# First states of a gated graph network: the two f16 parts added on GpSimd in place of VectorE

**Trace summary.** One profiled execution on the slowest core, in us unless ns is written; L12 is line 12 of the kernel. 1 busy time (PEld: TensorE's weight loads), 2 busy tenths in 40 slices (PEclk: granted clock), 3 DMA queues, 4 the chain that ended last, 5 costly groups with the idle time before them and its releaser, 6 DMA issues.

```text
span 1470.7 us, 20051 instructions
## 1 busy us (share of the span) xinstructions
PE 1442.9 (98%) x7015; PEld 673.0 (46%) x7015; DVE 1232.7 (84%) x1717; ACT 936.1 (64%) x1448; POOL 205.8 (14%) x369
## 2 busy tenths in 40 slices
PE   5999999999999999999999999999999999999999
PEld 3653444444444444444444444444444444444444
DVE  7989788888789888898778988889778888887778
ACT  4656666667568566776567666676665865556654
POOL 2440012400230004040203000422021100000000
PEclk9999999999999999999999999999999999999999
DMA  7213423371633333463522343346263232333323
GB/s 218 30 33 64 91 51 87 60 95 31 79 76 58 82 58 64 123 76 65 62 59 57 61 94 68 81 85 86 40 79 87 45 64 51 57 88 65 65 58 86
DMA packets 333155, 105.83 MB, mean 72 GB/s; under 512 B 310400, under 2 KB 327680, under 8 KB 333056
## 3 DMA queue, kind: packets, MB, share of 16 engines
q1 hardware_dynamic: 314816, 95.49, 32.0%
q0 software_dynamic: 16512, 8.39, 5.5%
q10 hardware_dynamic: 1728, 0.66, 0.2%
HBM read 13.24 MB, written 8.39 MB: 15 GB/s over the span
## 4 chain that ended last, share of the span: by engine, by line
PE 90%; DVE 6%; ACT 2%; issue 1%; DMA 1%; ACTq 0%; SPq 0%; DVEq 0%
PE ps_a L676 30%; PE ps_c L676 15%; PE ps_b L676 7%; PE ps_u L760 7%; PE ps_u L764 7%; PE ps_u L762 7%; PE ps_v L760 4%; PE ps_v L762 4%; PE ps_v L764 4%; PE ps_a L714 1%; PE ps_b L714 1%; PE ps_c L714 1%; DVE rh L1429 1%; DVE rh L1425 1%; DVE h_lo L1436 1%
## 5 line engine op out<-in xcount | busy, mean ns | idle before, releaser
L676 PE MATMUL ps_a<-t_hi,nx_hi 128*128 128x512 f16 x576 | 218.3, 379 | 1.3 <-ACT rh L1026 1.3
L676 PE MATMUL ps_a<-t_lo,nx_hi 128*128 128x512 f16 x576 | 218.3, 379 | 0.0
L676 PE MATMUL ps_a<-t_hi,nx_lo 128*128 128x512 f16 x576 | 218.3, 379 | 0.0
L1044 ACT ACTIVATE rh<-ps_v,bias,w_inv 128x512 f32<-128x512 f32 x160 | 123.9, 778 | 84.4 <-PE ps_v L764 84.4
L1040 ACT ACTIVATE m_hi<-rh 128x512 f16<-128x512 f32 x138 | 86.4, 628 | 112.0 <-DVE rh L1412 111.6
L1464 DVE TENSOR_TENSOR rh<-rh,area 128x512 f32<-128x512 f32 x160 | 109.7, 696 | 54.3 <-ACT rh L1049 50.7
L1026 ACT ACTIVATE rh<-ps_a 128x512 f32<-128x512 f32 x138 | 81.4, 590 | 109.0 <-PE ps_a L676 100.8
L1049 ACT ACTIVATE rh<-ps_u,bias,w_inv 128x512 f32<-128x512 f32 x160 | 120.1, 773 | 20.7 <-PE ps_u L764 19.0
L1057 ACT ACTIVATE area<-ps_u,bias,w_inv 128x512 f32<-128x512 f32 x160 | 122.0, 771 | 16.9 <-PE ps_u L764 16.9
L1425 DVE SCALAR_TENSOR_TENSOR rh<-rh,area 128x1024 f32<-128x1024 f32 x78 | 95.4, 1223 | 43.9 <-ACT rh L1044 43.5
L1468 DVE TENSOR_TENSOR rh_lo<-rh,rh_hi 128x512 f16<-128x512 f32 x160 | 109.9, 688 | 20.1 <-ACT rh_hi L1062 17.8
(11 more groups left out here) (245 smaller groups left out, 3147.0 us busy)
## 6 DMA issues: line engine op xcount, KB each, us to landing
xr<-in_x_dram SPq DMA_DIRECT2D x6, 1024.0 KB, 5.1
xr<-b_rows POOLq DMA_DIRECT2D x6, 1024.0 KB, 14.4
out_dram<-xr SPq DMA_DIRECT2D x5, 1024.0 KB, 4.2
area<-in_adj_dram SPq DMA_DIRECT2D x8, 512.0 KB, 8.4
nx_hi<-s SPq DMA_TRANSPOSE x128, 2.4
nx_lo<-s SPq DMA_TRANSPOSE x128, 2.5
area<-in_x_dram SPq DMA_DIRECT2D x2, 1024.0 KB, 5.4
area<-b_rows POOLq DMA_DIRECT2D x2, 1024.0 KB, 13.9
```

The lines of the kernel that those rows point to most:

```text
L676: last = nc.tensor.matmul(o[:, :], a[:, PLACE[k], j, :], b[:, k, j, :], start=(opens and j == 0 and n == 0), stop=(j == HB - 1 and n == 2) ...
L1044: nc.scalar.activation(cand[:, q, :], V_BANK[q][:, :], ACT.Tanh, bias=bias[:, BV:BV + 1], scale=w_inv[:, CAND:CAND + 1]).then_inc(cand_rea ...
```

**Timings so far.**

| | before |
|---|---|
| time, median of 3 runs | 1473.32 us |
| profiled execution | 1472.45 us, span 1470.7 us |
| TensorE (PE) busy | 1442.9 us, 98% |
| VectorE (DVE) busy | 1232.7 us, 84% |
| ScalarE (ACT) busy | 936.1 us, 64% |
| GpSimd (POOL) busy | 205.8 us, 14% |
| granted TensorE clock | full speed in all slices |
| the 16 adds of `first_h` | 1.22 us each (median), 102.4 to 1184.9 us |

**Computes.**

```
h = relu(layernorm(x));  x = x + (adj @ (h @ W0) + b0)
h = relu(layernorm(x))                      # the first state
5 times:
    m  = adj @ h;  av = [m, m];  u = h @ u3.T + c3
    z  = sigmoid(av @ w3.T + b3 + u)
    r  = sigmoid(av @ w4.T + b4 + u)
    hv = tanh(av @ w5.T + b5 + (r * h) @ u5.T + c5)
    h  = (1 - z) * h + z * hv
x = x + h
```

**Patch.**

`first_h` leaves VectorE's program. GpSimd runs the same add, with the same waits for the transposes, and two waits of its own: for the last rounding of the slot's old state, and in group 0 for VectorE's last pass over the rows of adj, which lay in the same tile. In group 0 it stands behind `normalise_late` of each slot; in later groups behind the moments of layer 1.

```diff
@@ GpSimd
-            for slot in range(2):
-                normalise_late(slot)
+            def first_h(p, slot):
+
+                if p > 0:
+                    pool.wait_ge(h16_lo_done, 2 * (n_step(p - 1, END, slot) + 1))
+                else:
+                    pool.wait_ge(t_lo_done, (KS + 1) * HB)
+                for k in range(2):
+                    part = (slice(None), slice(2 * k, 2 * k + 2), slice(None))
+                    pool.wait_ge(first_in[slot][k], 4 * 16 * (p + 1))
+                    nc.gpsimd.tensor_add(h[slot][part], h16_hi[slot][part], h16_lo[slot][part]
+                                         ).then_inc(h_first_done, 1)
+
+            normalise_late(0)
+            first_h(0, 0)
+            normalise_late(1)
+            first_h(0, 1)
...
                 for slot in range(2):
                     moments(pool, p, 1, slot)
+                for slot in range(2):
+                    first_h(p, slot)
@@ VectorE
-            def first_h(p, slot, parts=range(2)):
-                for k in parts:
-                    part = (slice(None), slice(2 * k, 2 * k + 2), slice(None))
-                    dve.wait_ge(first_in[slot][k], 4 * 16 * (p + 1))
-                    nc.vector.tensor_add(h[slot][part], h16_hi[slot][part], h16_lo[slot][part]
-                                         ).then_inc(h_first_done, 1)
...
                 rest_m(g, 3)
-                first_h(0, 0)
                 dve.wait_ge(h_first_done, 2)
...
                 rest_n(0, 1, 1, 2)
-                first_h(0, 1, range(1))
...
                     new_state(s - 1, other, 0)
-                    if first1:
-                        first_h(p, 1, range(1, 2))
                     new_state(s - 1, other, 1)
...
                 sum_m(g, 0, order_of(p, t, slot))
-                if first0 and p > 0:
-                    first_h(p, 0, range(1))
...
                 sum_m(g, 3, order_of(p, t, slot))
-                if first0 and p > 0:
-                    first_h(p, 0, range(1, 2))
...
                     rest_n(p, 1, 1, 2)
-                    first_h(p, 1, range(1))
```

**After the run.** New time over old: 1.0072, so slower.

The kernel takes 1483.6 us (median of 4 runs, 1483.32 to 1483.9) against 1473.01 us before (one more run than in the table above): the ratio is 1.0072, with a 95% interval of 1.0054 to 1.0089. It is slower by 10.6 us; 1469.0 us was forecast.

The account below looks back on a forecast made before the run. TensorE, busy for 98% of the span, was taken to bound the kernel. Gains of 2.3 us in group 0 and 2.4 us later made 4.7 us, less 0.4 us drag: 1473.3 - 4.3 = 1469.0 us, range 1467.2 to 1472.2.

Parts of the forecast that it names:

- a shorter VectorE queue pays only where TensorE waits behind it: Just behind the moved adds: time saved where TensorE waits reaches the end, since nothing downstream has slack.
- 2.3 us in group 0: Group 0, about 112 to 137 us: removing two adds moves the chain up 2.28 us, recovering about 2.3 of 3.3 us.
- 2.4 us in the three later groups: Later groups: TensorE waits 0.8 us in each, less than VectorE's 2.28 us gain, so 3 x 0.8 us comes back.
- the sixteen GpSimd adds take 3 to 4 us each and end in time for their readers: On idle GpSimd: some 3 to 4 us per add; first reads at 104.9 us (slot 0) and 140.5 us (slot 1).
- some drag on VectorE: GpSimd adds running beside VectorE: 0.4 us taken off the 4.7 us gain.
- The prediction's own counter-case: Dense chain: sharing SBUF stretches VectorE 40% over 14 us, 5.6 us a group, half reaching TensorE; about 1477 us; slower 0.08.

**Why the prediction was wrong.**

It said that TensorE bounds the kernel, and that a shorter VectorE queue pays only where TensorE waits behind it. That held: TensorE is busy for 98% of the span before and after, and, matmul by matmul, nearly all of the difference arises in the first steps of the four groups.

It said that taking the adds off VectorE gives 2.3 us in group 0 and 2.4 us in the three later groups, 4.7 us in all. That held. With the adds taken out altogether the kernel took 1468.25 us, 4.8 us less than before, and its trace shows 2.1 in group 0 and 2.8 in the others.

It said that the sixteen GpSimd adds take 3 to 4 us each and end in time for their readers. They took less, 2.1 to 3.0 us, and they did end in time: the first reader of slot 1 in group 0 started at 143.5 us, and the add ended at 123.9 us.

The step that failed was the next one: what the adds on GpSimd cost VectorE while they run. It was put at 0.4 us, "for some drag on VectorE", a size read from no row. It was 15.35 us: 1483.6 us with the adds on GpSimd against 1468.25 us with everything but them. **The main cause is that a GpSimd add with two inputs in SBUF keeps VectorE from running any operation that reads two SBUF tensors, until the add is over.** A 0.69 us operation that began inside an add took 2.62 us and ended 0.56 us after it. With a pass over as many elements but with one input in place of the add, the kernel took 1470.4 us (f16 input) and 1470.3 us (f32 input, the same bytes as the add). VectorE's same 1701 instructions were busy 24.8 us longer beside the 38.7 us of GpSimd adds. Many of the held operations are links of the chain to TensorE: they lead to the new state, behind which ScalarE empties ps_a, behind which the next product starts. Of the 24.8 us, 15.35 us reached the end. TensorE's wait for that copy went from 3.7 to 11.5 us, and fell to 1.1 us when nobody added. In the prediction's own terms: 1473.1 - 4.8 + 15.35 = 1483.6 us (the 15.35 us is the difference of the two kernels, so this divides the loss and does not test it).

The prediction's own counter-case, GpSimd stretching VectorE by 40% to give 1477 us, had the engines right and the form wrong, and was given a chance of 0.08. The hold is no percentage of VectorE's time: a 0.69 us operation took 2.62 us and a 1.22 us one 3.00 us, and operations beside them with one tensor in PSUM were not touched. The rows of before already had a hint: GpSimd's eight small passes at 98.7 us took 6.40 us together where eight equal ones had taken 3.44 us, with VectorE at its own two-input adds in between, and the same eight took 4.45 us in the kernel after, where those adds are gone. The prediction made no use of it.

The Trainium skill, "SBUF — State Buffer", section "Who interferes with whom", says that VectorE and GpSimd share one pair of SBUF ports, and that a VectorE instruction with two SBUF inputs contends with a GpSimd instruction that reads SBUF. The same page of the Trainium skill, section "Summary: rules for kernel authors", adds that of two such instructions the second to issue is fully blocked until the first has finished. For the two-input add the trace agrees, both ways round: VectorE's 0.69 us operation ended 0.56 us after the GpSimd add that it began in, and a VectorE operation begun 0.56 us ahead of one kept its 1.22 us. For a pass with one input the measurement differs and decides: a two-input VectorE operation was held only until about 0.9 us into a pass of 3.0 us, others of 0.68 us ran inside the pass from start to end, and VectorE was busy 0.6 us longer for each pass.

The page "GPSIMD Engine Reference" of the Trainium skill, section "Engine selection", puts an elementwise operation with two inputs at about twice as slow on GpSimd as on VectorE. Here the median was 2.37 us against 1.22 us, 1.9 times, as it says (2.12 us at best, 1.7 times). No reader waited for a slower add; its length cost time through the hold alone.

The expected sizes of two experiments failed too. With the slot 0 adds of groups 1 to 3 back on VectorE, 7.8 us were to come back and 1.3 did by the medians (1482.31 us), some 2.4 us in the one execution at full granted clock (1481.05 us); with the same adds put some 18 us later on GpSimd, where VectorE has slack, 2.0 us (1481.6 us). Each did remove the 1.8 us that TensorE lost at 450 us in group 1, but the slot 1 adds 30 us later then cost 1.9 instead of 0.9 us. Delays at two places of one chain can't simply be added.

**What to carry to other kernels.**

Moving an elementwise operation with two SBUF inputs from VectorE to GpSimd did not make it run beside VectorE here: each such add of 2.4 us held VectorE for 1.55 us on average, more than the 1.22 us that VectorE itself had needed for it. Before moving one, look at what VectorE runs in that stretch: two-tensor operations in SBUF on the path to TensorE speak against it, while operations with one tensor in PSUM and single-input statistics kept their times here (0.69 us and 0.86 us inside an add). A pass with one input is the cheaper kind to put on GpSimd, here at 0.6 us of hold each. The hold shows in no view of waits: VectorE's held operations only look longer, so compare the shortest and the longest of one kind (0.68 and 2.62 us).

**What the runs showed of the hardware.**

- The hold goes with GpSimd's number of inputs, or with the kind of instruction that changed with it, and not with its bytes: 1483.6 us with two f16 inputs, 1470.28 us with one f32 input of the same bytes, 1470.37 us with one f16 input, 1468.25 us with none.
- A one-input pass (2.8 us at best) holds a two-input VectorE operation only until about 0.9 us after GpSimd has got in, with f16 and f32 input alike: one begun 0.05 us into a pass took 2.06 us in place of 1.23, one begun 2.15 us into it 1.22. Why it is 0.9 us stays open.
- The two-input add on GpSimd (2.12 us at best, 2.43 us mean) is shorter than the one-input pass over the same elements (2.76 us at best with either input, 2.98 us mean with f16, 3.04 us with f32). VectorE's operations inside such a pass don't lengthen it: with three two-input ones inside it took 2.79 us. It grew where a two-input operation was already running when it began: to 3.68 us, with one that ended 1.05 us later.
- TensorE's granted clock fell to half for 3.4 us behind a wait of 2.24 us in the profiled execution of the kernel after, and stayed at full speed behind a wait of 2.2 us at the same place in those of two other kernels. The fall cost some 0.7 us.
